# x products and layer two of the first stage: three fp16 products of high and low halves in place of fp32 products

**Profile.** The page is one execution under the profiler, slowest core; times in us unless marked ns, Lnnn a source line. Parts: engine busy times, 40 slices in busy tenths (PEclk is TensorE's granted clock), DMA queues, the critical chain, the costliest instruction groups (busy, mean ns, idle before and its releaser), DMA issues.

```text
span 364.2 us, 6409 instructions
## 1 busy us (share of the span) xinstructions
PE 322.4 (89%) x1722; PEld 200.8 (55%) x1722; DVE 250.3 (69%) x567; ACT 149.6 (41%) x298; POOL 219.3 (60%) x224
## 2 busy tenths in 40 slices
PE   5599899799999999756898999999999999997960
PEld 3288666466666666521563556556556556553640
DVE  2737948578678676899627778777778776665730
ACT  1463155355755744433003443443443344343420
POOL 3616756778888676547261255877774677554451
PEclk9988769699999999985999899999999999998985
DMA  7999575985756548960066789999999899989762
GB/s 213 322 368 351 177 268 190 378 288 200 226 143 200 168 133 283 393 223 29 3 144 106 129 145 172 164 164 195 152 189 145 127 184 148 177 97 167 106 94 29
DMA packets 82473, 67.31 MB, mean 185 GB/s; under 512 B 65608, under 2 KB 73816, under 8 KB 81496
## 3 DMA queue, kind: packets, MB, share of 16 engines
q1 hardware_dynamic: 72760, 49.72, 55.4%
q0 software_dynamic: 8768, 14.42, 22.0%
q10 hardware_dynamic: 912, 2.77, 2.2%
HBM read 42.35 MB, written 12.12 MB: 150 GB/s over the span
## 4 chain that ended last, share of the span: by engine, by line
PE 56%; DMA 13%; DVE 10%; issue 9%; POOL 3%; POOLq 3%; ACT 2%; DVEq 0%; ACTq 0%
PE bank L1584 15%; PE bank L1368 10%; DMA out_rows<-region 7%; PE pair L1395 5%; DMA w_lo<-in_shiftZ 4%; PE pair L1594 4%; PE bank L1594 4%; PE bank L1359 3%; PE bank L1295 3%; PE bank L1347 3%; POOLq L567 2%; DMA region<-region 2%; DVE region L879 1%; POOL out_rows L580 1%; PE bank L1324 1%
## 5 line engine op out<-in xcount | busy, mean ns | idle before, releaser
L1584 PE MATMUL bank<-w_hi,region 128*128 x312 | 100.2, 384 | 0.0
L580 POOL DMA_INDIRECT out_rows<-region x39 | 62.8, 1610 | 56.3 <-ACT region L765 29.6
L472 POOL TENSOR_TENSOR w_lo<-region,w_hi 128x512 f16<-128x512 f32 x48 | 57.3, 1196 | 17.6 <-ACT w_hi L628 17.4
L1584 PE MATMUL bank<-w_lo,region 128*128 x156 | 59.7, 383 | 0.0
L561 POOL DMA_INDIRECT region<-u_rows,region x39 | 41.6, 1067 | 22.6 <-issue 16.6
L1584 PEld LDWEIGHTS bank<-w_hi,region 128*128 128x128 f16 x312 | 30.9, 99 | 34.4 <-issue 2.2
L1368 PE MATMUL bank<-region 128*128 128x256 f32 x192 | 49.7, 397 | 0.0
L757 ACT CAST region<-region 128x512 f16<-128x512 f32 x39 | 24.1, 618 | 53.7 <-DVE region L1260 33.6
L751 ACT ACTIVATE region<-region 128x512 f32<-128x512 f32 x39 | 24.6, 631 | 52.5 <-DVE region L1252 51.5
L628 ACT CAST w_hi<-region 128x512 f16<-128x512 f32 x48 | 29.7, 620 | 38.0 <-DVE region L879 37.9
L1264 DVE TENSOR_TENSOR region<-region 128x512 f16<-128x512 f32 x39 | 27.0, 693 | 26.2 <-ACT region L757 24.1
(11 more groups left out here) (201 smaller groups left out, 515.6 us busy)
## 6 DMA issues: line engine op xcount, KB each, us to landing
region<-in_W1T SPq DMA_DIRECT2D x8, 512.0 KB, 3.7
region<-in_W3T SPq DMA_DIRECT2D x8, 512.0 KB, 4.6
region<-in_W2T SPq DMA_DIRECT2D x8, 512.0 KB, 4.0
region<-in_biases SPq DMA_DIRECT2D x3, 1280.0 KB, 9.0
u_rows<-region SPq DMA_DIRECT2D x8, 256.0 KB, 4.1
region<-in_int_W SPq DMA_DIRECT2D x2, 768.0 KB, 7.5
region<-in_xT SPq DMA_DIRECT2D x1, 1536.0 KB, 8.9
region<-in_x_tok SPq DMA_DIRECT2D x1, 1280.0 KB, 6.8
```

Of the source, the lines that this page charges most:

```text
L472: pool.tensor_tensor(w_lo[:, e * WE + h * HALF:e * WE + (h + 1) * HALF], w_full[h % 3], w_hi[:, e * WE + h * HALF:e * WE + (h + 1) * HALF] ...
L580: pool.indirect_dma_start(out, bass.IndirectOffsetOnAxis(ap=slot_rows[:, 1, i:i + 1], axis=0), y_gated[i % 2], None, compute_op=ALU.add).t ...
L1584: last = pe.matmul(bank_[:, :], rowsT[q][:, (part_ + c) * P:(part_ + c + 1) * P], w_[:, ds(at + (w + c * H), H)], start=(n == 0), stop=(n ...
```

**Starting point.**

- Time, median of three (range): 362.92 us (362.45 to 365.57)
- The profiled execution: own time, span: 365.91 us, 364.2 us
- Busy over the span: TensorE, VectorE, GpSimd, ScalarE: 322.4, 250.3, 219.3, 149.6 us
- Steady blocks of the first stage: about 75 to 145 us of the span
- End of the first stage, slots and start of the experts' products: about 145 to 200 us
- Mean granted TensorE clock: 0.922 of full speed

**Reference program.**

```python
h = _ln(_ln(x, pw_g[ids], pw_b[ids]), cp_g[c], cp_b[c])
t = _ln(x, tm_g[c], tm_b[c]);  s = _ln(x, ms_g[mask], ms_b[mask])
m = x + net_m;  n = x + net_n;  r = x + net_r          # one row of a small network per batch
w = softmax(aw)
cat = concatenate([w[0]*h, w[1]*t, w[2]*m, w[3]*n, w[4]*r, w[5]*s], -1)       # 1536 wide
u = _ln(silu(cat @ int_W1 + int_b1) @ int_W2 + int_b2, int_g, int_be)          # layer one, layer two
scores = softmax(u @ Wg.T);  top two experts, gates
g = silu(u @ (W1 + lora1).T + b1) * (u @ (W3 + lora3).T + b3)                  # per expert
x = x + sum over the two experts of gate * (g @ (W2 + lora2).T + b2)
```

**Change tried.** The product of x and `wx`, and layer two, are each made of three fp16 products (high by high, high by low, low by high) that add up in PSUM. The weights are scaled by 64 and split once; x and z are split in each block, the high half by a ScalarE cast, the low half by a VectorE subtraction. The products of x for block b+1 move ahead of layer two of block b; the gains of h and one `lora` go between layer two's two tiles. The order of VectorE's work in a block changes, the statistics of x for blocks 3 to 7 are taken in one piece before the first block, and the prefill of the output rows with x moves from SyncE's queue to ScalarE's, in block 3. The last expert's weight loads move ahead of those of the biases.

```diff
-X_GROUP = (1, 2, 2, 3, 3, 4, 4, 4)
+X_GROUP = (1, 2, 2, 3, 3, 3, 3, 3)
...
-        wx = part(DC * D).rearrange("p (c n) -> p c n", c=DC)
-        int_w2v = part(DC * (D + E)).rearrange("p (c n) -> p c n", c=DC)
+        wx = part(DC * D, F16).rearrange("p (s c n) -> p s c n", s=2, c=DC)
+        int_w2v = part(DC * (D + E), F16).rearrange("p (s c n) -> p s c n", s=2, c=DC)
...
+        hi6 = w_hi[:, (E - 2) * WE:E * WE].bitcast(F32)
+        wx_f = hi6[:, 0:DC * D].rearrange("p (c n) -> p c n", c=DC)
+        w2_f = hi6[:, DC * D:DC * (2 * D + E)].rearrange("p (c n) -> p c n", c=DC)
+        halves = [hi6[:, DC * (2 * D + E):DC * (2 * D + E) + DC * BT]]
+        halves += [xT_flat[:, b * DC * BT:(b + 1) * DC * BT] for b in range(NB - 1)]
+        x_split = [v.bitcast(F16).rearrange("p (s c t) -> p s c t", s=2, c=DC) for v in halves]
+        z_split = w_hi[:, E * WE - 2 * HALF:].rearrange("p (s c t) -> p s c t", s=2, c=DC)
...
-                    sp.wait_ge(S.l1_ps, 6)
+                    sp.wait_ge(S.l2_ps, 6)
                     load_biases(5, 7)
                 load_weights(e, (2,))
-                if e == 1:
-                    sp.dma_start(out[0:T, :], a.x).then_inc(S.out_in, 16)
-                    sp.dma_start(out[T:T + PAD, :], a.x[0:PAD, :]).then_inc(S.out_in, 16)
 
             store_rows(NB - 3)
             load_weights(E - 1, (0,))
+            load_lora(E - 1, slice(0, LK13), 4)
+            load_weights(E - 1, (1,))
             sp.wait_ge(S.xhat, TILES)
             sp.wait_ge(S.h_pre, NB)
             sp.wait_ge(S.xT_ps, NB)
             load_biases(0, 2)
+            load_lora(E - 1, slice(LK13, LORA), 6)
             load_biases(4, 5)
-            load_lora(E - 1, slice(0, LK13), 4)
-            load_weights(E - 1, (1,))
             sp.wait_ge(S.prod_h, NB)
             load_biases(2, 4)
-            load_lora(E - 1, slice(LK13, LORA), 6)
             load_weights(E - 1, (2,))
             store_rows(NB - 2)
             sp.wait_ge(S.l1_ps, NB)
...
-            lora_low(2)
             pool.wait_ge(S.v, 6)
             pool.tensor_tensor(v_rs, v_ve, minus_half[:, 0:3 * NBATCH], ALU.pow).then_inc(S.v_rstd, 1)
+            lora_low(2)
             lora_low(3)
+            pool.wait_ge(S.w2c, 12)
+            for columns in (slice(0, D), slice(D, D + E)):
+                pool.tensor_tensor(int_w2v[:, 1, :, columns], w2_f[:, :, columns], int_w2v[:, 0, :, columns],
+                                   ALU.subtract).then_inc(S.w2c, 1)
...
-                after(act, S.l2_ps, b)
+                after(act, S.zT, 4 * b)
                 for c in range(DC):
                     n = b * DC + c
-                    act.activation(zT[:, c, :], ps_l1[:, c * BT:(c + 1) * BT], ACT.Silu,
+                    act.activation(zT[:, c, :], ps_l1[:, c * BT:(c + 1) * BT], ACT.Silu, scale=1.0 / WSCALE,
                                    bias=bias_blk[:, n:n + 1]).then_inc(S.zT, 1)
+                act.wait_ge(S.zT, 4 * b + DC)
+                after(act, S.l2_ps, b)
+                act.copy(z_split[:, 0], zT).then_inc(S.zT, 1)
+
+            def x_high(b):
+                act.wait_ge(S.xT_first if b < 2 else S.xT_rest, 16)
+                after(act, S.x_split, 2 * b)
+                act.copy(x_split[b][:, 0], xT[:, b]).then_inc(S.x_split, 1)
...
-            act.activation(wx, int_w1x[:, 0:DC, :], ACT.Copy, scale=mixw[:, 2:3]).then_inc(S.wx, 1)
+            act.activation(wx_f, int_w1x[:, 0:DC, :], ACT.Copy, scale=mixw[:, 2:3]).then_inc(S.wx, 1)
             act.wait_ge(S.lora_scaled, 2)
             for half in (slice(0, LORA // 2), slice(LORA // 2, LORA)):
                 act.copy(lora_h[:, half], lora_f[:, half]).then_inc(S.lora_hi, 1)
+            x_high(0)
+            act.wait_ge(S.wx, 3)
+            act.copy(wx[:, 0], wx_f).then_inc(S.wx, 1)
             xhat(1)
+            act.wait_ge(S.w2c, 9)
+            act.copy(int_w2v[:, 0, :, 0:D], w2_f[:, :, 0:D]).then_inc(S.w2c, 1)
             copy_xT(1)
-            hhat(1)
             act.wait_ge(S.v_ps, 1)
-            act.copy(int_w2v[:, :, D:], ps_n[:, 2 * D - DC * E:].rearrange("p (c e) -> p c e", c=DC)).then_inc(S.w2v, 1)
+            v_cols = ps_n[:, 2 * D - DC * E:].rearrange("p (c e) -> p c e", c=DC)
+            act.activation(w2_f[:, :, D:], v_cols, ACT.Copy, scale=WSCALE).then_inc(S.w2c, 1)
+            act.wait_ge(S.w2c, 11)
+            act.copy(int_w2v[:, 0, :, D:], w2_f[:, :, D:]).then_inc(S.w2c, 1)
+            x_high(1)
...
+                if b == 3:
+                    act.dma_start(out[0:T, :], a.x).then_inc(S.out_in, 16)
+                    act.dma_start(out[T:T + PAD, :], a.x[0:PAD, :]).then_inc(S.out_in, 16)
...
+            def x_low(b):
+
+                dve.wait_ge(S.x_split, 2 * b + 1)
+                dve.tensor_tensor(x_split[b][:, 1], xT[:, b], x_split[b][:, 0], sub).then_inc(S.x_split, 1)
+
+            def z_low(b):
+
+                dve.wait_ge(S.zT, 4 * b + 3)
+                dve.tensor_tensor(z_split[:, 1], zT, z_split[:, 0], sub).then_inc(S.zT, 1)
...
-                dve.wait_ge(S.wx, n - 2)
-                dve.scalar_tensor_tensor(wx, int_w1x[:, (n - 2) * DC:(n - 1) * DC, :], mixw[:, n:n + 1], wx, mul, add).then_inc(S.wx, 1)
+            mix_w1x(3)
             networks_center()
+            mix_w1x(4)
             shift_x(1, 3, 2)
+            networks_variance()
+            x_low(0)
+            dve.wait_ge(S.wx, 4)
+            dve.tensor_tensor(wx[:, 1], wx_f, wx[:, 0], sub).then_inc(S.wx, 1)
             center_w2()
-            networks_variance()
             scale_h(1)
+            shift_path(1)
             networks_scale()
             split_shift()
             stats_h(1)
             moments_h(1)
-            dve.wait_ge(S.x_rest, 16)
-            stats_x(3, 5)
+            x_low(1)
             shift_h(1)
             products_x(1)
-            moments_x(3, 5)
+            z_low(0)
             merge(0)
+            dve.wait_ge(S.x_rest, 16)
+            stats_x(3, NB)
+            moments_x(3, NB)
+            products_h(1)
+            merge(1)
             dve.wait_ge(S.onehot_ids_rest, 16)
             onehot_of(slice(FIRST_IDS, T))
-            products_h(1)
-            merge(1)
             dve.wait_ge(S.const, 9 + PER_WORD)
             dve.tensor_copy(before[:, :], setup_f).then_inc(S.const_d, 1)
             dve.tensor_copy(ident16[:, :], ident[:, :]).then_inc(S.const_d, 1)
...
                 n = b * HALVES - BEHIND
                 scale_h(b + 1)
+                merge(n)
+                shift_path(b + 1)
                 stats_h(b + 1)
-                merge(n)
                 moments_h(b + 1)
                 if b == 1:
-                    shift_x(3, 5, 3)
+                    shift_x(3, NB, 3)
                     dve.wait_ge(S.norm_in, 16)
                 raw_logits(b - 1)
+                merge(n + 1)
                 logits(b - 1)
-                merge(n + 1)
                 scale_c(b - 1)
                 shift_h(b + 1)
                 merge(n + 2)
-                if b == 1:
-                    stats_x(5, NB)
-                    moments_x(5, NB)
-                if b == 2:
-                    shift_x(5, NB, 4)
                 finish_u(b - 1)
                 sort_logits(b - 1)
                 find_experts(b - 1)
+                x_low(b + 1)
                 merge(n + 3)
-                products_x(b + 1)
-                merge(n + 4)
+                z_low(b)
+                products_x(b + 1, lambda: merge(n + 4))
                 products_h(b + 1)
                 merge(n + 5)
...
             merge(n + 2)
             finish_u(b - 1)
             merge(n + 3)
+            z_low(b)
             positions(early, 1)
             merge(n + 4)
...
-            def x_term(b, c):
-                for n in range(DC):
-                    at_ = (b * DC + n) * BT
-                    pe.matmul(ps_l1[:, c * BT:(c + 1) * BT], wx[:, n, c * P:(c + 1) * P], xT_flat[:, at_:at_ + BT],
-                              start=(b > 0 and n == 0), stop=False, skip_group_check=(b == 0))
-
-            def product_terms(b, c, between=None):
+            def shift_term(b, c):
+                return pe.matmul(ps_l1[:, c * BT:(c + 1) * BT], gain_tab[:, SHIFT, c * P:(c + 1) * P],
+                                 onehot[:, b * BT:(b + 1) * BT], start=False, stop=(b == 0), skip_group_check=True)
+
+            def x_terms(b):
+
+                pe.wait_ge(S.x_split, 2 * b + 2)
+                if b:
+                    pe.wait_ge(S.zT, 4 * b - DC)
+                for c in range(DC):
+                    for m, (half, w_) in enumerate(((0, 0), (0, 1), (1, 0))):
+                        for n in range(DC):
+                            pe.matmul(ps_l1[:, c * BT:(c + 1) * BT], wx[:, w_, n, c * P:(c + 1) * P], x_split[b][:, half, n, :],
+                                      start=(b > 0 and c + m + n == 0), stop=False, skip_group_check=True)
+                    if b:
```

(115 more changed lines are left out.)

**Predicted.** TensorE was taken to bound the steady blocks; 5.1 us gained over six blocks, less 1.5 (early blocks) and 0.4 (last block), plus 1.5, made about 4.7 us less: 358.2 us, range 353.5 to 363.5.

**Effect.** Run time went up by 4.1%.

The kernel after takes 380.5 us (median; 377.61 to 384.39) where the one before took 363.0 us (median). The ratio is 1.041, 95% interval 1.031 to 1.051: slower by 4%, above the forecast range. Some executions of either kernel run a few per cent longer than the rest: the times given here are medians of all executions, the ratios compare the undisturbed ones alone. The profiled execution has a span of 376.1 us against 364.2 us.

A forecast was written before the change was run, and what follows sets the result against it.

The forecast's parts named there:

- TensorE's share: Steady blocks: 24 fp16 products (2.64 us) replace fp32 ones of 3.91 us, making TensorE's block 1.27 us shorter, at 12.4 us.
- The added VectorE work: Each block: two VectorE subtractions of 0.69 us join, bringing VectorE from 9.95 to 11.3 us busy of 12.4 us.
- The wait for the other engines: Steady blocks: TensorE waits 0.3 to 0.5 us a block, leaving a gain of about 0.85 us in each of six.
- The early blocks: Before the first block: some four more VectorE operations of 0.69 us, partly in idle time, lose 1.5 us.
- The last block: Cast and subtraction between Silu and layer two cost 1.4 us; x products done earlier give back about one; 0.4 us lost.
- The prefill: Moving it away from the crowded start, with the last weights loaded earlier, may give 1 us.
- The rival named in the prediction: VectorE and GpSimd set the block at 14 us, first block 2 us later, about 367 us; slower by over 1%: 0.12.

**Why the prediction was wrong.**

The forecast was 358.2 us, some 4.7 us less than before; the kernel took 380.5 us, slower by 4%. The main cause: one VectorE instruction, the subtraction that makes the fp16 low half of z, took 3.8 to 4.3 us in four of eight blocks instead of 0.69 us, and TensorE's layer two waits for it in each. It reads two tensors in SBUF, the on-chip memory of the tiles, and it was held until GpSimd had ended an unbroken row of three subtractions, which also read SBUF: in each of the four blocks it ended 0.56 or 0.57 us behind the row. With a single wait added that makes GpSimd hold its row back until z's low half is done, the instruction took 0.69 us in every block, the span fell from 376.1 to 365.3 us, and the ratio to the kernel before from 1.041 to 1.003. With one of its inputs read from PSUM, the memory of TensorE's sums, it took 0.69 us beside such a row.

The Trainium skill, "SBUF — State Buffer", section "Who interferes with whom", states the rule: a VectorE instruction with two SBUF inputs contends with a GpSimd instruction that reads SBUF, and one with at most one SBUF input, outside the two-port modes, doesn't. The runs agree on both sides: 3.77 to 4.27 us with two, 0.69 us with one, and the weights' `merge`, with one input in PSUM, stayed within 669 to 690 ns in all its 48 instances. The section "SBUF: two separate sides" of the same page of the Trainium skill says that whichever of the two starts first gets the shared port pair for its whole instruction, and the other is blocked. Here VectorE's recorded start was the earlier one, by 0.02 to 0.53 us, in all four blocks, and yet it was held, and for three instructions in a row.

Point by point:

- **TensorE's share.** The prediction priced the 24 fp16 products that replace a block's fp32 ones at 0.11 us each. Right in kind: x fell from 1.93 to 1.42 us and layer two from 1.98 to 1.46 us. TensorE's busy time a block went from 13.68 to 12.7 or 12.8 us, against the 12.4 us forecast; the 264 columns and the first product of a group cost more than 0.11 us.
- **The added VectorE work: the step that failed.** It was priced at 0.69 us for each of the two subtractions, from a row of the second stage. There GpSimd gives out indirect transfers and runs no elementwise work; in the first stage of the kernel before it was busy 12.7 of 15 us, 10.2 of them in subtractions of 128x512 tiles, which read SBUF. The price was right for the x half (0.67 us, 1.2 us once) and about six times too low for the z half in four blocks.
- **The wait for the other engines.** The prediction let TensorE wait 0.3 to 0.5 us a block for them. Too small even without the collision. In the kernel where GpSimd yields, the good blocks take 13.5 to 13.7 us with TensorE busy 12.7 or 12.8: the fp16 products' gain of 0.9 us is nearly used up by VectorE, busy 12.0 to 13.3 us a block where 11.3 was forecast. Part of that error was in the start value: the prediction scaled VectorE's busy time of a 15 us window to 9.95 us a block, and cut at layer two the blocks of the kernel before show 10.43 us. With the two subtractions left out, and all products kept, a block took 12.9 to 13.1 us.
- **The early blocks.** The added VectorE work ahead of the first block was expected to lose 1.5 us. Layer two of block 0 started at 50.4 instead of 47.2 us, that of block 1 at 68.8 instead of 66.5, although it too had met the collision; where GpSimd yields it started at 67.2, a loss of 0.7 us.
- **The last block.** Forecast to lose 0.4 us by the cast and the subtraction ahead of its layer two: from layer two of block 6 to that of block 7 it took 13.28 us where it had taken 12.84.
- **The prefill.** The move of the output rows' prefill was counted as a gain of up to 1 us, shared with the earlier weight loads. With the collision out, one block took 16.5 us, with TensorE waiting 2.0 us for the low-rank factors. Put back to its old place, with GpSimd still yielding, it made an early block 19.7 us long (5.0 us of waiting; ratio 1.012, 1.004 to 1.020). So in the changed kernel the prefill delays the small loads beside it, a cost that the forecast left out, but moving it wasn't a loss.
- **The rival named in the prediction**, that VectorE and GpSimd set the block, stretching each other to 14 us a block and 367 us in all, named the right two engines. It took the stretch for a matter of load, and so missed its size: 17.3 us a block.

The sum, from layer two of block 1 to that of block 7: before 84.0 us, after 93.6 us, with the yield 84.2 us. The rest of the 11.9 us between the spans is 2.3 us ahead of it and 1.5 us from there to the first expert product (39.14 against 37.65 us), less 1.5 us in the experts' products, which the change doesn't touch. That the kernel with the yield comes out even hides two unlike differences: the block after layer two of block 1 took 16.42 us before, at a granted clock of 0.83, and 13.51 us with the yield, at full clock; the block that met the late load took 16.51 us where it had taken 13.68; and the others gained next to nothing.

What stays open: with layer two back in fp32 and the x half and the new order kept, the kernel was still slower than before (ratio 1.032, 1.022 to 1.042). Late transfers and VectorE's wait for the gains of h (13.0 us in six waits) are seen in its trace, but weren't isolated. So it isn't shown that the new order costs nothing, only that removing the collision gave back nearly all of what the changed kernel lost.

**What to carry to other kernels.**

Before adding a VectorE operation with two SBUF inputs, look at what GpSimd does at that moment of the block, and take its price from a row that has the same neighbour. Where the result is on the chain, either keep one input in PSUM or let GpSimd wait for it; a wait added to an engine with time to spare made the span 10.8 us shorter here. And when a block is bound by one engine with another at nine tenths of its time, the time saved on the first is only worth what the second leaves: 0.9 us of TensorE's work bought at most 0.2 us a block.

**What the runs showed of the hardware that was not expected.**

- In four blocks the VectorE subtraction of z, held by GpSimd, wasn't let in between GpSimd instructions that follow without a gap: it took 3.8 to 4.3 us beside three instructions of 1.1 us. In block 6 it was let in: it took 1.38 us and ended 0.54 us behind the first of two subtractions, and the second took 1.52 instead of 1.09 us. The records show no gap between these two either. The cast that the second one needs ended only 0.11 us before the first was over, and whether that made the difference isn't shown.
- The same subtraction lost even when its recorded start was the earlier one: in block 2 it started at 82.37 and the row at 82.81 us, during an indirect gather's last 0.4 us. In blocks 5 and 7 it started 0.56 us ahead of the next subtraction, with nothing else on GpSimd, and took 0.69 us. Beside the gather alone, where GpSimd yields, it took 0.69 us too. Why it didn't finish most of its work first in block 2 isn't settled.
- Operations that meet just one GpSimd instruction are stretched too: the addition that finishes u went from a median of 686 ns before to 1110 ns after, with no change to it but its place in the block. In block 6 it ended 0.55 us behind that instruction.
